# Normalised token tiles of a recurrent stage turned by DMA transposes instead of TensorE transposes

## The edit

The normalised tile in HT is turned by a DMA transpose issued by SyncE, from HT straight into H. The transposes on TensorE, ScalarE's copies out of PSUM, and their turns in the rotation of the PR banks are gone. The time columns of H begin at offset 16 instead of 2. HT still has two buffers, each free again when its transpose has landed.

```diff
-        H = fsb("H", [128, 2, CH, FT + 2], BF16)
+        H = fsb("H", [128, 2, CH, FT + 16], BF16)
...
-        def tr_pe(pe, t):
-            n = rot_t(t)
-            pe.wait_ge(act_done.sem, act_done.at("h", t))
-            rot_free_pe(pe, n)
-            dst = rot(n).bitcast(BF16)
-            for c in range(CH):
-                i = pe.transpose(dst[:, c * 128:c * 128 + 128],
-                                 HT[:, t % 2, c * 128:c * 128 + 128], cbf("ident"))
-            i.then_inc(pe_done.sem, pe_done.tick("tr", t))
+        def h_landed(e, t):
+            e.wait_ge(ht_in[t % 4], 16 * (t // 4 + 1))
+
+        def rot(i):
+            return PR[:, 512 * i:512 * i + 512]
...
                     for j in range(2):
-                        rot_free_pe(pe, rot_v(ps, j))
-                        gemm_pe(pe, rot(rot_v(ps, j)), WV, XV, 2 * p + j, "v", ps, j)
+                        if ps:
+                            pe.wait_ge(act_done.sem, act_done.at("rg", ps - 1, j))
+                        gemm_pe(pe, rot(j), WV, XV, 2 * p + j, "v", ps, j)
...
                     for j in range(2):
-                        rot_free_pe(pe, rot_r(ps, j))
-                        gemm_pe(pe, rot(rot_r(ps, j)), WR, XR, 2 * p + j, "r", ps, j)
-                    if ps + 5 < NT:
-                        tr_pe(pe, ps + 5)
+                        pe.wait_ge(act_done.sem, act_done.at("vt", ps, j))
+                        gemm_pe(pe, rot(j), WR, XR, 2 * p + j, "r", ps, j)
...
         def dx_v(v, b):
-            v.wait_ge(act_done.sem, act_done.at("ht", 4 * b + 3))
+            for t in range(4 * b, 4 * b + 4):
+                h_landed(v, t)
...
         def h_s(s, t):
...
             if t >= 2:
-                s.wait_ge(pe_done.sem, pe_done.at("tr", t - 2))
+                h_landed(s, t - 2)
...
-        def ht_s(s, t):
-            b, tc = t // 4, t % 4
-            s.wait_ge(pe_done.sem, pe_done.at("tr", t))
...
-            s.activation(H[:, b % 2, :, 2 + tc * 128:2 + tc * 128 + 128],
-                         rot(rot_t(t)).bitcast(BF16).rearrange("p (c n) -> p c n", c=CH),
-                         AF.Copy).then_inc(act_done.sem, act_done.tick("ht", t))
...
+        def ht_y(y, t):
+            b, tc = t // 4, t % 4
+            y.wait_ge(act_done.sem, act_done.at("h", t))
+            if b >= 2 and tc == 0:
+                y.wait_ge(dve_done.sem, dve_done.at("mix", 2, b - 2))
+                y.wait_ge(pool_done.sem, pool_done.at("hc", b - 1))
+            y.dma_start_transpose(out=H[:, b % 2, :, 16 + tc * 128:16 + tc * 128 + 128],
+                                  in_=HT[:, t % 2, :]).then_inc(ht_in[tc], 16)
...
         def front_y(y):
             y.dma_start(out=SMW[:], in_=smallw).then_inc(smw_in, 16)
             for t in range(6):
                 xa_y(y, t)
+            for t in range(4):
+                ht_y(y, t)
...
             for ps in range(NPS + 6):
...
                 if ps + 6 < NT:
                     xa_y(y, ps + 6)
+                if ps == 0:
+                    ht_y(y, 4)
+                if ps + 5 < NT:
+                    ht_y(y, ps + 5)
```

More of the change, by code:

```diff
@@ L115 @@
     tensor_tensor_scan = tensor_scalar_max = reduce_max = reciprocal = _op
-    wait_ge = then_inc = nop = bn_stats = bn_aggr = _op
+    wait_ge = then_inc = nop = bn_stats = bn_aggr = dma_start_transpose = _op
 def build(nc):
@@ L157, in build @@
         xz_in = [sem(f"xz{k}_in") for k in range(2)]
+        ht_in = [sem(f"ht{k}_in") for k in range(4)]
         x1_out = [sem(f"x1_{k}_out") for k in range(6)]
@@ L442, in rwkv_pe @@
         def rwkv_pe(pe):
-            pe.wait_ge(cbf_in, 16)
-            for t in range(4):
-                tr_pe(pe, t)
             for ps in range(NPS + 5):
@@ L456, in rwkv_pe @@
                         gemm_pe(pe, kpair(ps, j), WK, XK, 2 * p + j, "k", ps, j)
-                    if ps == 0:
-                        tr_pe(pe, 4)
                     if p == 0:
@@ L656, in attn_pe @@
             R = A[l]
+            if l == 0:
+                pe.wait_ge(cbf_in, 16)
             pe.wait_ge(wa_in[l], 16)
@@ L850, in dx_v @@
                 cs = slice(4 * q, 4 * q + 4)
-                v.tensor_tensor(DX[:, cs, :], H[:, b % 2, cs, 2:FT + 2],
-                                H[:, b % 2, cs, 1:FT + 1], ALU.subtract
+                v.tensor_tensor(DX[:, cs, :], H[:, b % 2, cs, 16:FT + 16],
+                                H[:, b % 2, cs, 15:FT + 15], ALU.subtract
                                 ).then_inc(dve_done.sem, dve_done.tick("dx", b, q))
@@ L871, in mix_v @@
                         v.wait_ge(dve_done.sem, dve_done.at("sv0", m))
-                v.tensor_tensor(X[:, cs, :], X[:, cs, :], H[:, b % 2, cs, 2:FT + 2],
+                v.tensor_tensor(X[:, cs, :], X[:, cs, :], H[:, b % 2, cs, 16:FT + 16],
                                 ALU.add
@@ L1266, in h_s @@
                          ).then_inc(act_done.sem, act_done.tick("h", t))
-        def ht_s(s, t):
-            b, tc = t // 4, t % 4
-            s.wait_ge(pe_done.sem, pe_done.at("tr", t))
-            if b >= 2 and tc == 0:
-                s.wait_ge(dve_done.sem, dve_done.at("mix", 2, b - 2))
-                s.wait_ge(pool_done.sem, pool_done.at("hc", b - 1))
-            s.activation(H[:, b % 2, :, 2 + tc * 128:2 + tc * 128 + 128],
-                         rot(rot_t(t)).bitcast(BF16).rearrange("p (c n) -> p c n", c=CH),
-                         AF.Copy).then_inc(act_done.sem, act_done.tick("ht", t))
         def sc_s(s, m, b):
@@ L1292, in vr_s @@
                 s.wait_ge(pe_done.sem, pe_done.at("v", ps, j))
-                s.activation(VT[:, k, j, :], rot(rot_v(ps, j)), AF.Copy
+                s.activation(VT[:, k, j, :], rot(j), AF.Copy
                              ).then_inc(act_done.sem, act_done.tick("vt", ps, j))
@@ L1298, in vr_s @@
                 s.wait_ge(pe_done.sem, pe_done.at("r", ps, j))
-                s.activation(RG[:, k, j, :], rot(rot_r(ps, j)), AF.Sigmoid
+                s.activation(RG[:, k, j, :], rot(j), AF.Sigmoid
                              ).then_inc(act_done.sem, act_done.tick("rg", ps, j))
@@ L1362, in rwkv_s @@
                 h_s(s, t)
-                if t >= 1:
-                    ht_s(s, t - 1)
-            ht_s(s, 3)
             sc_s(s, 0, 0)
@@ L1369, in rwkv_s @@
             sc_s(s, 2, 0)
-            ht_s(s, 4)
             h_s(s, 5)
@@ L1385, in rwkv_s @@
                 else:
-                    if ps + 5 < NT:
-                        ht_s(s, ps + 5)
                     if ps + 6 < NT:
@@ L1650, in front_g @@
             g.memset(CAA[:], 0.0).then_inc(pool_done.sem, pool_done.tick())
-            g.memset(H[:, 0, :, 1:2], 0.0
+            g.memset(H[:, 0, :, 15:16], 0.0
                      ).then_inc(pool_done.sem, pool_done.tick("init"))
@@ L1680, in front_g @@
                     b = ps // 4 + 1
-                    g.wait_ge(act_done.sem, act_done.at("ht", 4 * b - 1))
+                    h_landed(g, 4 * b - 1)
                     if b >= 2:
                         g.wait_ge(dve_done.sem, dve_done.at("dx", b - 2, 1))
-                    g.tensor_copy(H[:, b % 2, :, 1:2], H[:, 1 - b % 2, :, FT + 1:FT + 2]
+                    g.tensor_copy(H[:, b % 2, :, 15:16],
+                                  H[:, 1 - b % 2, :, FT + 15:FT + 16]
                                   ).then_inc(pool_done.sem, pool_done.tick("hc", b))
```

## What the kernel has to compute

```python
def rwkv(x, decay, first, mix_k, mix_v, mix_r, W_k, W_v, W_r, W_o):
    x_prev = pad(x[:, :-1, :])                     # tokens shifted by one
    xk = x * mix_k + x_prev * (1 - mix_k)          # xv, xr alike
    k, v, r = xk @ W_k, xv @ W_v, sigmoid(xr @ W_r)
    wkv = scan over time of (aa, bb, pp) with k, v, decay, first
    return (r * wkv) @ W_o

x = x + layernorm(rwkv(layernorm(x), ...))
x = x + layernorm(ffn(layernorm(x), ...))          # 2 x (local attention + gated FFN)
```

## Where the time went without the edit

| | |
|---|---|
| time, median of 3 runs | 2110.23 us (2099.79 to 2113.15) |
| span of the profiled execution, slowest core | 2118.2 us |
| spans of its eight cores | 2103.8 to 2118.2 us |
| granted clock, the two dies | 0.924 and 0.924 |
| TensorE busy | 1731.2 us, 82% |
| VectorE busy | 1105.6 us, 52% |
| ScalarE busy | 927.0 us, 44% |
| SyncE's queue (hardware_dynamic) | 120.96 MB, 16.8% of 16 engines |
| GpSimd's queue (software_dynamic) | 59.87 MB, 18.7% of 16 engines |

### One profiled run, no edit

The page is one execution under the profiler, slowest core; times in us unless marked ns, Lnnn a source line. Parts: engine busy times, 40 slices in busy tenths (PEclk is TensorE's granted clock), DMA queues, the critical chain, the costliest instruction groups (busy, mean ns, idle before and its releaser), DMA issues.

```text
span 2118.2 us, 32695 instructions; the slowest of 8 cores (2103.8 to 2118.2 us)
## 1 busy us (share of the span) xinstructions
PE 1731.2 (82%) x10296; PEld 868.5 (41%) x10488; DVE 1105.6 (52%) x1632; ACT 927.0 (44%) x1743; POOL 404.8 (19%) x428
## 2 busy tenths in 40 slices
PE   4664757757777767999999997777775999999997
PEld 2221323323444444444444443444544444444443
DVE  6989886755676764222222213667666243333423
ACT  6677776544666652221212212566664222222220
POOL 2211101224333211010101014332320102020302
PEclk9877867778999988999999998999996999999999
DMA  9401211483544364430202064344345912030201
GB/s 190 82 20 35 80 40 63 94 206 69 125 96 115 83 146 103 79 119 1 104 16 81 29 127 95 82 102 108 91 108 112 179 50 90 31 110 15 99 18 60
DMA packets 81787, 182.93 MB, mean 86 GB/s; under 512 B 6098, under 2 KB 27090, under 8 KB 81620
## 3 DMA queue, kind: packets, MB, share of 16 engines
q0 software_dynamic: 38080, 59.87, 18.7%
q1 hardware_dynamic: 43540, 120.96, 16.8%
HBM read 194.53 MB, written 46.15 MB: 114 GB/s over the span
## 4 chain that ended last, share of the span: by engine, by line
PE 63%; DVE 18%; issue 9%; ACT 8%; DMA 1%; DVEq 1%; POOL 0%; ACTq 0%; POOLq 0%; SPq 0%
PE bg_l L756 14%; PE ba_l L756 14%; PE by_l L786 14%; PE psa_l L519 4%; DVE MX_l L1075 4%; PE psa_l L650 3%; PE pr L421 3%; PE po L436 2%; PE psa_l L571 2%; DVE SS_l L1061 2%; PE pk L421 2%; DMA XB<-x 1%; PE psa_l L526 1%; DVE T_l L1047 1%; PE psa_l L593 1%
## 5 line engine op out<-in xcount | busy, mean ns | idle before, releaser
L1210 DVE SCALAR_TENSOR_TENSOR HACT_l<-ba_l,SMW,GE_l 128x512 bf16<-128x512 f32 x176 | 132.2, 751 | 443.5 <-PE ba_l L756 423.0
L756 PE MATMUL bg_l<-HB_l,W1G_l 128*128 128x512 bf16 x1378 | 332.2, 381 | 1.7 <-issue 0.2
L756 PE MATMUL ba_l<-HB_l,W1G_l 128*128 128x512 bf16 x1382 | 330.4, 380 | 1.4
L1564 ACT ACTIVATE GE_l<-bg_l,SMW 128x512 bf16<-128x512 f32 x176 | 120.9, 687 | 449.7 <-PE bg_l L756 416.4
L786 PE MATMUL by_l<-W2P_l,HACT_l 128*128 128x512 bf16 x1376 | 305.7, 379 | 1.7
L1075 DVE TENSOR_REDUCE MX_l<-psa_l 128x2 f32<-128x1280 f32 (+4 forms) x128 | 169.3, 1322 | 79.4 <-PE psa_l L576 40.8
L756 PEld LDWEIGHTS bg_l<-HB_l,W1G_l 128*128 128x128 bf16 x1408 | 138.1, 98 | 169.1 <-issue 5.2
L756 PEld LDWEIGHTS ba_l<-HB_l,W1G_l 128*128 128x128 bf16 x1408 | 137.5, 98 | 166.4
L786 PEld LDWEIGHTS by_l<-W2P_l,HACT_l 128*128 128x128 bf16 x1408 | 137.0, 98 | 163.5
L1467 ACT ACTIVATE PRB_l<-psa_l,MX_l 128x640 bf16<-128x640 f32 (+4 forms) x256 | 183.7, 726 | 40.8 <-DVE MX_l L1075 36.6
L519 PE MATMUL psa_l<-WQKV_l,HQ_l 128*128 128x512 bf16 x724 | 187.7, 404 | 10.2 <-DVE HQ_l L1021 5.5
(11 more groups left out here) (157 smaller groups left out, 2434.3 us busy)
## 6 DMA issues: line engine op xcount, KB each, us to landing
W1G_l<-w1i POOLq DMA_DIRECT2D x10, 2048.0 KB, 17.9
YR_l<-ya SPq DMA_DIRECT2D x32, 512.0 KB, 3.7
yb<-YR_l SPq DMA_DIRECT2D x32, 512.0 KB, 3.7
YL_l<-yb SPq DMA_DIRECT2D x64, 256.0 KB, 4.7
YS_l<-yb SPq DMA_DIRECT2D x32, 512.0 KB, 3.5
W2P_l<-w2p POOLq DMA_DIRECT2D x10, 1024.0 KB, 33.2
YT_l<-ya POOLq DMA_DIRECT2D x64, 128.0 KB, 3.8
ya<-YS_l SPq DMA_DIRECT2D x16, 512.0 KB, 2.6
```

What stands on the lines that cost most here:

```text
L756: i = pe.matmul(bank[:], R.W1G[j // 4][:, kc, s_ % 8 * 128: s_ % 8 * 128 + 128], R.HB[:, kc, :], start=(kc == 0), stop=(kc == CH - 1))
L1210: v.scalar_tensor_tensor(R.HACT[:, j, :], R.BA[jp][:], smw(f"b1i{l}")[:, 2 * j:2 * j + 1], R.GE[:, jp, :], ALU.add, ALU.mult).then_inc(dve ...
L1564: s.activation(R.GE[:, jp, :], R.BG[jp][:], AF.Gelu, bias=smw(f"b1i{l}")[:, 2 * j + 1:2 * j + 2]).then_inc(act_done.sem, act_done.tick("ge ...
```

## Timing with the edit

New time over old: 1.0132, so slower.

| | before | after |
|---|---|---|
| time, median | 2111.69 us (4 runs) | 2147.15 us (4 runs) |
| ratio, 95% interval | | 1.0132 (1.0097 to 1.0168) |
| span of the profiled execution, slowest core | 2118.2 us | 2144.6 us |
| spans by core | 2103.8 to 2118.2 us | 2112.7 to 2144.6 us |
| ScalarE busy | 927.0 us | 914.5 us |

The kernel is 1.3% slower, 28 us by the ratio. The quotient of the two medians in the table is 1.017, the upper end of the interval; against 15 later executions of the kernel before, whose median was 2119.55 us, the same 2147.15 us is 1.013. The text goes by the ratio.

What follows compares the result with a forecast made beforehand. The prediction took no engine as full up to about 450 us, VectorE as busiest from 100 to 250 us, and the recurrence as a chain on VectorE. It summed 2110 + 12 + 5 - 5 = 2122 us, range 2099 to 2160.

Steps and rivals of the forecast that it cites:

- Where the time is lost: First block, at the start: waits for transposes to land, 12 us lost, which the recurrence behind, a chain on VectorE, never recovers.
- How long a landing takes there: First block, beside the weight loads: 9 to 11 us for each of two landings, 12 us lost.
- risk upward: SyncE's queue: a transpose taking 20 us or more holds back its other loads and stores; 2150 us and above.
- Two buffers: First block: with two HT buffers, tile 2 waits until transpose 0 has landed, so two landings pass in series.
- its formula: First block: complete near 16.2 + 2L us for a landing of L; before the change it was at 23.7.
- What the removed work was worth: ScalarE's copies, 16.1 us, and TensorE's transposing matmuls, 11.4 us, are removed; little ends the stage, 5 us saved.
- Tile 4: Behind the first block: ScalarE waits for the landing of tile 4 before it writes tile 6, 5 us more.
- Later transposes: After the start: each transpose has about one step, 20 us, to land and should be hidden.
- The sum: Whole kernel: 2110 + 12 + 5 - 5 = 2122 us, range 2099 to 2160.
- The likeliest case: Whole kernel: time within 1% of before, chance 0.58; slower by over 1% had 0.36, faster 0.06.

## Looking back

### Why the prediction was right about the place of the loss and wrong about its size

The main cause: the four DMA transposes of the first block run beside the weight loads and land late. So the first DX, which needs all four tiles, starts at 48.2 us instead of 23.9 us (medians of eight cores), and the recurrence behind it gives next to nothing back. 24.3 us of 2112 us is 1.15%; measured was 1.3% (1.0 to 1.7%). The runs show that the weight loads cause it: with them held back until the four transposes had landed, the first DX started at 24.1 us. That the two share the time of the DMA engines is read from the profile, where the weights' packets took 93.1% of it from 15 to 45 us; no run separates this from another limit that both would share.

- **Where the time is lost.** The prediction put it in the first block, as waits for landings that nothing hides. This held. With only the first four tiles back on TensorE and ScalarE the kernel took 1.0011 of before (0.9985 to 1.0038); with only these four turned by DMA it took 1.0094 (1.0064 to 1.0125).
- **How long a landing takes there: this step failed.** It was taken as 9 to 11 us, from x loads that took 11.3 us for 512 KB, and the loss as 12 us. The two landings on the chain took 18.11 and 13.29 us, and the loss was 24 us. The longer one came near the 20 us that the prediction had named as its risk upward. The second transpose was issued while the first was on its way, and the engines finished them about 7.5 us apart: tile 2 could be written at 26.06 us, tile 3 at 33.54. What had to be priced was the rate of four transposes beside a full queue, not one landing taken twice.
- **Two buffers: this step failed too.** The prediction explained the loss by two landings in series, as two buffers force them. That describes the chain (its formula, with the measured landings, gives 16.2 + 18.1 + 13.3 = 47.6 us) but is not what sets its length. With four buffers no tile waited for a landing, and DX still started at 48.2 us, at 1.0129 of the time before: SyncE's issues grew from 1.25 us to 6.5 to 7.4 us instead. With the weight loads held back and two buffers as before, the landings were 4.13 and 3.09 us and DX started at 24.1 us.
- **What the removed work was worth.** The forecast counted 5 us saved, from pieces of the chain of waits that passed through a copy. Between the first and the fourth DX nothing was saved that the traces show: the median distance was 274.3 us before, 274.0 with DMA transposes in the first block alone (the later copies and transposes kept), and 274.0 with all of them removed. VectorE was busy 41 to 46 of every 50 us from 100 to 250 us, before and after. Over the whole span, cores of about the same granted clock (0.918 to 0.926) were 2 to 3 us faster in the mean with the later copies removed (2132.1 against 2133.8 us, and 2107.7 against 2110.3), so a small saving is not excluded. Our reading, which no run tested by itself, is that a piece of 1 us on ScalarE's part of the chain had VectorE's work right beside it, which took its place.
- **Tile 4.** The 5 us for the wait of tile 6 on transpose 4 was too much. That transpose landed after 17.0 us, but ScalarE waited for it only 1.89 us, and the second DX was 23.8 us behind that of the kernel before (medians of eight cores, 129.3 against 105.5), no more than the first.
- **Later transposes.** "Hidden in a step of 20 us" held. In quiet stretches they landed in 3.1 to 3.4 us.
- **The sum.** It came to 2122 us against 2147.15 us measured, which is inside the range only because that reached up to 2160. The likeliest case was named as within 1%, and that missed. Of its three terms, the loss of 12 us at the start should have been 24, and the 5 us for tile 4 and the 5 us saved, both close to nothing, cancelled each other by luck. With 24 in place of 12 + 5 - 5 the sum is 2134 us, 1.1% above before.

The Trainium skill, in "DMA: Bandwidth & Descriptors", section "Queues, rings and completion order", says that each DMA engine goes round-robin between the queue rows it has work for, a packet at a time. The traces agree in direction: a transpose landed in 3.1 us with the other queue idle, and in 18.11 and 13.29 us while the weight loads' packets took 93.1% of the engines' time. In that stretch the profile counts 3935 packets of SyncE's queue and 4387 of GpSimd's, nearly as many, but 1.04 and 4.43 MB. In what order an engine took them, no run here shows.

One thing stays open. In the profile after, two of the eight cores needed 282 us from the first DX to the last, where the other six needed 273 to 275; before it was 274 to 277. These two had the lowest granted clock, 0.912, against 0.921 to 0.936. The kernel with the first block back on TensorE had a similar spread: 273 and 275 us at 0.931 to 0.932, and 280 to 285 us at 0.902 to 0.914. Over all executions the lower clock goes with the later DMA transposes: in the four kernels that have them, 18 of 21 executions had a core at 0.917 or less; in the two that turn tiles 4 to 15 on TensorE, 4 of 20. In the mean such cores took 11 to 13 us longer than those at 0.918 to 0.926 of the same kernel (2144.9 against 2132.1 us after, 2123.3 against 2110.3 before). Why the clock is lower there was not tried. With the first block back on TensorE, all that lies behind the start, the lower clock included, came to 0.11% of the whole, at most 0.4%. The remainder between the 1.15% of the start and the 1.3% measured is of that size.

### What to carry to other kernels

Before moving work from a compute engine to DMA, look at what the DMA engines do in just that stretch. A transfer that is hidden in the steady state can stand in the open at the start, where all weights arrive, and there it is priced by the rate it gets beside the other queue, not by its latency alone. A deeper buffer does not help a transfer that is held up by other traffic; the first tiles can stay on an engine that is idle then, as TensorE was. And a short piece on the chain of waits need not be worth its length if a busy engine stands right beside it: here none of the 5 us forecast showed between the first and the fourth DX, with VectorE busy 41 to 46 of 50 us. Where the time is that of the slowest of eight cores, compare also the granted clock of each: here it was lower more often in the kernels with the later DMA transposes, and the cores that had it took 11 to 13 us longer.

### What the runs showed of the hardware

A DMA transpose of 128 x 1024 bf16 within the on-chip memory went as 1056 packets of some 248 bytes in the mean (16896 packets and 4.19 MB more on SyncE's queue, for 16 transposes). In a quiet stretch SyncE was occupied 1.25 us with issuing it, and it landed after 3.1 to 3.4 us; a plain 256 KB store took 2.2 us. Beside full weight loads it landed after 12.4 to 18.9 us. When one was issued while another was on its way there, the issue itself grew to as much as 8.4 us. So back-to-back transposes also hold up what stands behind them: with four buffers SyncE was occupied with issuing four of them from 13.0 to 36.0 us, and the small store behind them was issued at 36.15 us. With TensorE's transposes and ScalarE's copies for the first four tiles, beside the same weight loads, the first DX started between 23.1 and 25.1 us on every core of both kernels that did so. The mean granted clock of a core was 0.917 or less in 18 of 21 executions of the kernels with DMA transposes for tiles 4 to 15, and in 4 of 20 of the two without.
